# A triangle-update and expert block: everything behind the triangle product moved to a channel-major layout, in two halves

## The edit

Everything behind the triangle product is rewritten. The group is turned to channel-major once, right after the triangle product, and stays so (partition = one of 4 token slots x 32 channels). Weights then stand still and multiply a whole 512-column group in one product; biases are one number per partition, and go into ScalarE's sigmoid and one VectorE operation. The deviations come from ScalarE's square root. The first norm's inverse root is turned, spread by a product, and multiplied in. The second norm is not multiplied in: the experts get the centred value, the router's bias is multiplied by the deviation, the probabilities by its inverse, and the experts' bias is carried by writing the deviation over the first channel's row of each replica (that weight row now carries the bias; the other channels are taken against the first). The weights' three parts of 8 experts lie at a stride of 32 columns, so a turned group has 24 rows per token slot, and the spread product takes one slot's 24 rows. Three of eight products go to GpSimd. All is done in two halves of the tokens.

```diff
-        POOL_N = [0, 4]
+        POOL_N = [0, 2, 5]
...
+                sp.wait_ge(s_zf, 2 * p + 2)
                 for r in range(R):
...
+                        sp.dma_start(to[C * e:C * e + C, :],
+                                     triF[C * r:C * r + C, 2 * p * W:(2 * p + 2) * W]).then_inc(s_xr[p][r], 16)
+                if p % 2 == 0:
+                    continue
+                sp.wait_ge(s_sf, p // 2 + 1)
+                for q in (p - 1, p):
+                    for r in range(R):
+                        sp.wait_ge(s_xr[q][r], 16 * R)
+                        for g in (2 * q, 2 * q + 1):
+                            row = g % HG * C + E * r
+                            sp.dma_start(xrep(g, r)[0:P:C, :], stdF[p // 2][row:row + R, :]).then_inc(s_xd[q], 16)
...
+            def centred4(g):
...
+                pool.tensor_tensor(grid(square_home(g)), grid(col(tri, g)),
+                                   nmean[:, g * JG:(g + 1) * JG].unsqueeze(2).broadcast_to([P, JG, C]),
+                                   ALU.add).then_inc(s_cen, 1)
+            def residual(g):
+                triF_ready(pool, g)
+                pool.tensor_tensor(col(xi, g), col(xi, g), col(triF, g), ALU.add).then_inc(s_resp, 1)
+            def closed(g):
...
+                pool.tensor_tensor(col(xi, g), col(xi, g), col(xk, g), ALU.add).then_inc(s_x1, 1)
-            groups(pool, residual)
-            groups(pool, shifted)
-            xhat(0)
...
+            def out_gate(g):
+                act.wait_ge(s_g, g + 1)
+                act.activation(col(xk, g), ring_bank(("g", g)), ACT.Sigmoid, bias=lcp("og_b")).then_inc(s_gs, 1)
+            def tri_std(h):
+                act.wait_ge(s_tvar, HG * (h + 1))
+                act.activation(std[:, h * HN:(h + 1) * HN], ssum[:, h * HN:(h + 1) * HN], ACT.Sqrt,
+                               bias=eps[:, :], scale=1.0 / C).then_inc(s_tstd, 1)
+            def square_and_copy(g):
...
+                act.activation(col(ring, g % HG), ring_bank(("z", g)), ACT.Square).then_inc(s_q5, 1)
+                act.activation(col(triF, g), ring_bank(("z", g)), ACT.Copy).then_inc(s_zf, 1)
...
+            def spread_root(h):
+                pe.wait_ge(s_rf, h + 1)
+                wait(pe, s_ts, HG * h)
+                for g in range(HG):
+                    m = pe.matmul(ps[:, HELD + g, :], lcp("slot")[slot_rows(g), :], rootF[h][slot_rows(g), :],
+                                  start=True, stop=True)
+                m.then_inc(s_rb, 1)
+            def update(g):
...
+                pe.matmul(ring_bank(("u", g)), w4U[:, :], col(tri, g), start=True, stop=True).then_inc(s_u, 1)
+            def centre_x1(g):
...
+                pe.matmul(ring_bank(("z", g)), centre, col(xi, g), start=True, stop=True).then_inc(s_z, 1)
+            def variance(h):
...
+                for g in range(HG):
+                    m = pe.matmul(ring_bank(("var", h))[slot_rows(g), :], lcp("slot_mean"), col(ring, g),
+                                  start=True, stop=True)
...
+            for g in range(4, G):
+                turn_tri(g)
+            keep_warm(HELD, STAY_WARM)
+            turn_root(0)
+            spread_root(0)
...
-                    pe.matmul(ps[:, SPREAD[n % 4], :], selb[0:KW, n * P:(n + 1) * P],
-                              w3F[0:KW, bass.ds(g * W, W)], start=True, stop=True).then_inc(s_wb, 1)
+                    pe.matmul(ps[:, HELD + n % 4, :], selb[rows, h * P:(h + 1) * P], col(w3F, g)[rows, :],
+                              start=True, stop=True).then_inc(s_wb, 1)
...
-            split_selected(split_a[:, 0:R * C], split_b[:, 0:R * C], part_b[:, 0:R * C], bias4[:, :])
...
-                dve.tensor_tensor(v, v, gates[:, slot * W:(slot + 1) * W], ALU.mult).then_inc(s_u3, 1)
-                dve.wait_ge(s_res, g + 1)
-                dve.wait_ge(s_u3, g + 1)
-                dve.tensor_tensor(x1[:, bass.ds(g * W, W)], v, xi[:, bass.ds(g * W, W)], ALU.add).then_inc(s_x1, 1)
...
+            def tri_scaled(g):
...
+                dve.tensor_tensor(col(tri, g), ps[:, HELD + g % HG, :], col(triF, g), ALU.mult).then_inc(s_ts, 1)
+            def gated_update(g):
...
+                dve.scalar_tensor_tensor(out=col(xk, g), in0=ring_bank(("u", g)), scalar=cb[:, 0:1],
+                                         in1=col(xk, g), op0=ALU.add, op1=ALU.mult).then_inc(s_ug, 1)
...
-            scale_logits(0)
-            bias_logits(0)
```

More of the change, by code:

```diff
@@ L104, in bass_metaformer @@
         w1 = sb("w1m", R * F1)
[L105 to L113, removed]
+        w4U = sb("w4U", P)
+        w4in = sb("w4in", P)
+        cb = sb("cb", 1)
+        eps = sb("eps", 1)
+        selb = sb("selb", 2 * P, BF16)
+        ident_b = sb("ident_b", P, BF16)
         logit = sb("logit", N * E)
@@ L116, in bass_metaformer @@
         pair = sb("pair", 4 * N)
-        w3 = sb("w3", N * PARTS * E, BF16)
+        w3 = sb("w3", N * C, BF16)
         w3F = sb("w3F", N * N // R, BF16)
-        wcopy = sb("wcopy", 2 * W)
+        wcopy = sb("wcopy", 3 * W)
+        rootT = [sb(f"rootT{h}", W) for h in range(2)]
+        rootF = [sb(f"rootF{h}", W) for h in range(2)]
+        stdF = [sb(f"stdF{h}", W) for h in range(2)]
+        logitF = [sb(f"logitF{h}", W) for h in range(2)]
+        root5 = sb("root5", N)
+        warm_root = sb("warm_root", 1)
         def ecp(name):
@@ L181, in bass_metaformer @@
[L181 to L184, removed]
+             "remainder_ready", "part_ready", "second_picked", "second_weighed", "probabilities_scaled"))
+        s_wt = sem("weights_turned")
+        s_wf = sem("weights_F_ready")
+        s_xr = [[sem(f"replicated{p}_{r}") for r in range(R)] for p in range(G // 2)]
+        s_xd = [sem(f"std_replicated{p}") for p in range(G // 2)]
@@ L196, in bass_metaformer, with expert_half @@
         block = ctx.enter_context(nc.Block())
-        SPREAD = [2, 3, 6, 7]
         def prod(slot, n):
-            return (tri, triF)[slot][:, n * W:(n + 1) * W]
-        POOL_N = [0, 4]
+            return (work, prod1)[slot][:, n * W:(n + 1) * W]
+        POOL_N = [0, 2, 5]
         VECTOR_N = [n for n in range(2 * R) if n not in POOL_N]
-        VECTOR_UP_TO = [sum(n <= 2 * r + 1 for n in VECTOR_N) for r in range(R)]
-        POOL_UP_TO = [sum(n <= 2 * r + 1 for n in POOL_N) for r in range(R)]
+        def expert_half(n):
+            return n // R
@@ new lines, in bass_metaformer, with ring_bank, ring_wait @@
+        HELD = 4
+        BY_VECTOR = [1, 3]
+        def ring_bank(job):
+            return ps[:, RING.index(job) % 4, :]
+        def ring_wait(eng, job):
+            k = RING.index(job)
+            if k < 4:
+                return
+            kind, n = RING[k - 4]
+            if kind == "t":
+                if n in BY_VECTOR:
+                    eng.wait_ge(s_f4v, BY_VECTOR.index(n) + 1)
+                else:
+                    eng.wait_ge(s_f4, copied_by_scalar(n))
+                return
+            done = {"g": s_gs, "u": s_ug, "z": s_zf, "root": s_rf, "var": s_sf, "std": s_r5, "logit": s_lf,
+                    "turn": s_lg, "w": s_wf, "y": s_yf}[kind]
+            eng.wait_ge(done, n + 1)
@@ L239, in wait, with copied_by_scalar, triF_ready @@
+        def copied_by_scalar(g):
+            return sum(n <= g and n not in BY_VECTOR for n in range(G))
+        def triF_ready(eng, g):
+            if g in BY_VECTOR:
+                eng.wait_ge(s_f4v, BY_VECTOR.index(g) + 1)
+            else:
+                eng.wait_ge(s_f4, copied_by_scalar(g))
         def wait(eng, semaphore, value):
@@ L374, in _ @@
                         masked(turn * 2 + n, n, p)
-            pool.wait_ge(s_xi, 16)
+            def centred4(g):
+                pool.wait_ge(s_tmean, g // 2 + 1)
+                wait(pool, s_tvar, g - 3)
+                pool.tensor_tensor(grid(square_home(g)), grid(col(tri, g)),
[5 more added lines that the diff above has]
+            def closed(g):
+                pool.wait_ge(s_ug, g + 1)
+                pool.wait_ge(s_resp, g + 1)
+                pool.tensor_tensor(col(xi, g), col(xi, g), col(xk, g), ALU.add).then_inc(s_x1, 1)
             pool.wait_ge(s_trs, 4)
             pool.wait_ge(s_trd, 4)
-            def residual(g, slot):
-                pool.tensor_tensor(xi[:, bass.ds(g * W, W)], xi[:, bass.ds(g * W, W)],
-                                   tri[:, bass.ds(g * W, W)], ALU.add).then_inc(s_res, 1)
-            groups(pool, residual)
[L387 to L392, removed]
-            groups(pool, shifted)
+            for g in range(4):
+                centred4(g)
+            pool.wait_ge(s_xi, 16)
+            residual(0)
+            residual(1)
+            for g in range(4, G):
+                centred4(g)
+            residual(2)
+            closed(0)
+            residual(3)
+            closed(1)
+            closed(2)
+            closed(3)
+            residual(4)
+            residual(5)
+            residual(6)
+            closed(4)
```

(301 more changed lines are left out.)

577 lines of the change are left out of this document (193 added, 384 removed), and 6 rows, old and new, of the table RING.

## What the kernel has to compute

```
x = x + conv(ln(x))                         # ln over the 32 channels
t = x;  x = t + ffn(ln(t))

conv(z_raw):
  z = ln(z_raw)*ln1_w + ln1_b
  proj = (z@lrp_w.T + lrp_b) * mask * sigmoid(z@gate_w.T + gate_b)
  left, right = split(proj, 2)              # 32 channels each
  tri = einsum('ikc,jkc->ijc', left, right) # the triangle product
  go = sigmoid(tri@og_w.T + og_b)
  return tri + go*((ln(tri)*ln2_w + ln2_b)@op_w.T + out_bias)

ffn(t):                                     # 8 experts, the best 2 of a token
  p = softmax(t@router_w + router_b); top_p, top_i = top_k(p, 2)
  top_p = top_p / sum(top_p)
  return sum_k top_p[k] * (t@expert_w[top_i[k]] + expert_b[top_i[k]])
```

## Where the time went without the edit

| | |
|---|---|
| median of 3 runs (lowest to highest) | 190.43 us (187.69 to 191.78) |
| profiled execution: its time, its span | 187.8 us, 185.8 us |
| VectorE busy | 151.6 us, 82% of the span |
| TensorE busy; loading weights (overlaps) | 132.6 us, 71%; 88.3 us, 48% |
| GpSimd busy; ScalarE busy | 90.6 us, 49%; 75.4 us, 41% |
| chain that ended last | VectorE 41%, TensorE 38%, GpSimd 6%, issue 6%, ScalarE 4% |
| granted TensorE clock, mean | 0.917 |

### Profiler output for the unedited kernel

The page is one execution under the profiler, slowest core; times in us unless marked ns, Lnnn a source line. Parts: engine busy times, 40 slices in busy tenths (PEclk is TensorE's granted clock), DMA queues, the critical chain, the costliest instruction groups (busy, mean ns, idle before and its releaser), DMA issues.

```text
span 185.8 us, 2730 instructions
## 1 busy us (share of the span) xinstructions
PE 132.6 (71%) x874; PEld 88.3 (48%) x874; DVE 151.6 (82%) x266; ACT 75.4 (41%) x141; POOL 90.6 (49%) x75
## 2 busy tenths in 40 slices
PE   6648608397779799959999644171397778999972
PEld 2226406175569699949999634040242232311110
DVE  0899899968479159998799998999679999799981
ACT  3347533155612486312665656112333446422210
POOL 1140995537840695143543318249525834555530
PEclk9996975879999999996999999659669999999999
DMA  5996000000000000000000000798950397589412
GB/s 147 350 448 265 0 0 0 2 0 0 4 0 0 4 2 0 4 0 0 0 4 0 2 0 0 159 210 204 208 128 0 73 209 169 116 199 244 181 56 113
DMA packets 5532, 16.25 MB, mean 87 GB/s; under 512 B 1296, under 2 KB 1296, under 8 KB 5392
## 3 DMA queue, kind: packets, MB, share of 16 engines
q1 hardware_dynamic: 5520, 16.11, 30.9%
HBM read 5.62 MB, written 2.10 MB: 41 GB/s over the span
## 4 chain that ended last, share of the span: by engine, by line
DVE 41%; PE 38%; POOL 6%; issue 6%; ACT 4%; DMA 2%; POOLq 0%; DVEq 0%; ACTq 0%
PE ps L839 9%; PE ps L826 7%; POOL gates L353 4%; PE ps L712 4%; PE ps L759 3%; DVE stats L1066 3%; PE ps L757 3%; DVE tri L1212 3%; DVE stats L931 3%; DVE ring L976 3%; DVE lr L982 3%; PE ps L776 2%; PE ps L677 2%; DMA xk<-in_x_k 2%; PE ps L730 2%
## 5 line engine op out<-in xcount | busy, mean ns | idle before, releaser
L353 POOL TENSOR_TENSOR gates<-gates,late_sb 128x512 f32<-128x512 f32 x16 | 20.8, 1316 | 13.3 <-ACT gates L490 13.1
L826 PE MATMUL ps<-w3F,selb 96*128 96x512 bf16 (+1 forms) x64 | 21.5, 403 | 6.5 <-DVE triF L1212 3.2
L391 POOL TENSOR_TENSOR sq<-sq,cb 128x512 f32<-128x512 f32 x8 | 12.8, 1600 | 20.0 <-DVE sq L1088 20.0
L677 PE MATMUL ps<-w1m,ring 64*128 64x256 f32 x128 | 20.1, 465 | 1.5 <-DVE w1m L1003 0.8
L826 PEld LDWEIGHTS ps<-w3F,selb 96*128 96x128 bf16 x64 | 5.3, 100 | 27.0 <-DVE triF L1212 9.2
L677 PEld LDWEIGHTS ps<-w1m,ring 64*128 64x128 f32 x128 | 14.8, 235 | 5.3 <-issue 1.3
L982 DVE TENSOR_TENSOR lr<-ps,gates 128x512 f32<-128x512 f32 x16 | 10.9, 688 | 7.0 <-POOL gates L353 6.8
L608 ACT ACTIVATE wcopy<-ps 128x512 f32<-128x512 f32 x16 | 9.5, 595 | 16.5 <-PE ps L826 12.0
L662 PE MATMUL ps<-early_sb,ring 128*128 128x128 f32 x32 | 6.1, 322 | 13.4 <-DVE lr L982 10.8
L1066 DVE TENSOR_REDUCE stats<-gates 128x16 f32<-128x512 f32 x16 | 10.9, 680 | 5.4 <-ACT gates L524 5.2
L759 PE MATMUL ps<-w4m,triF 128*128 128x128 f32 x64 | 15.1, 320 | 0.0
(11 more groups left out here) (122 smaller groups left out, 330.3 us busy)
## 6 DMA issues: line engine op xcount, KB each, us to landing
xi<-ring SPq DMA_DIRECT2D x32, 128.0 KB, 2.3
xk<-ring SPq DMA_DIRECT2D x32, 128.0 KB, 2.3
xi<-in_x_i SPq DMA_DIRECT2D x1, 2048.0 KB, 13.0
out<-lr SPq DMA_DIRECT2D x8, 256.0 KB, 2.5
xk<-in_x_k SPq DMA_DIRECT2D x4, 256.0 KB, 5.6
xk<-in_x_k SPq DMA_DIRECT2D x2, 512.0 KB, 7.1
late_sb<-in_late SPq DMA_DIRECT2D x1, 874.5 KB, 8.9
early_sb<-in_early SPq DMA_DIRECT2D x1, 513.0 KB, 5.3
```

Source lines behind the costliest of these rows:

```text
L353: pool.tensor_tensor(v, v, m, ALU.mult).then_inc(s_gm, 1)
L391: pool.tensor_tensor(v, v, cb[:, :].unsqueeze(1).broadcast_to([P, JG, C]), ALU.add)\
L677: m = pe.matmul(ps[:, 4 * slot + 2 * p + b, q % 2 * 2 * F1:(q % 2 + 1) * 2 * F1], fring[rows, slot * W + q * P:slot * W + (q + 1) * P], w1 ...
L826: pe.matmul(ps[:, SPREAD[n % 4], :], selb[0:KW, n * P:(n + 1) * P], w3F[0:KW, bass.ds(g * W, W)], start=True, stop=True).then_inc(s_wb, 1)
```

## Expected

The prediction took the kernel before as bound by VectorE in fixed order, with TensorE beside it. From 190.4 us it took 17 ahead of the experts and 7 within them, gave 2 back, and forecast 168 us, range 158 to 182.

## Timing with the edit

The edit cost 6.0% of the run time.

The changed kernel takes 200.46 us (median; 197.55 to 202.58), the kernel before 189.94 us (187.49 to 191.78): a ratio of 1.060, 95% interval 1.0525 to 1.0684. It is slower. The ratios here compare the faster executions of each kernel alone, since some executions of a kernel are over 1.5% longer than its fastest. The profiled execution took 198.84 us with a span of 197.0 us.

What follows compares the result with a forecast made beforehand.

Steps and rivals of the forecast that it cites:

- a TensorE that idles more, at a lower clock: Whole kernel: 2 us given back in the sum, taking the forecast from 166 to 168 us.
- A group at 4.2 us instead of 4.7: Among the experts: VectorE from seven passes to six, GpSimd from two products to three, 3.8 us at 1272 ns.
- the forecast 7 us within the experts: Experts' stage: 43 us instead of 50, from shorter groups with less routing in between.
- 17 us ahead of the experts: Between triangle product and experts: 17 us less VectorE work, first expert product near 118 us, a gain of 17 us.
- x1 would be whole near 104 us: Ahead of the experts: GpSimd's 24 passes, about 32 us, become the limit; x1 whole near 104 instead of 109.
- The second part: From whole x1 to first expert product: variance, root, logits, two turns, three roundings, about 13 us; first product near 118.
- the loss as possible: GpSimd and VectorE slow each other, turn chain repeats per half, half clock doubles it: experts near 138, 195 us; slower 0.07.

## Review

### Why the forecast of a gain was wrong

**Main cause: TensorE's clock among the experts.** The change let each spread product read only its token slot's 24 rows, where the kernel before read 96. From 135 us to the end the granted clock was 0.58 of 2.4 GHz, mostly at the lower of its two levels, against 0.97 before; eight products of the experts' sums took 1.87 us instead of 0.99 where it was low, a group there 7.4 us instead of 4.7, and the stage 59.3 us instead of 47.5. With the same spreads reading all 128 rows through a matrix that is zero outside the slot, and nothing else changed, the clock was 0.94 over the stage, the sums took 0.99 us, the stage 47.5 us, and the kernel 186.1 us instead of 200.5. That one form of product turned a gain of about 2% into a loss of 6%.

The Trainium skill's page "TensorE: Matmul & The Clock Gate", section "Part 1: The HAM clock gate", says that the clock is granted by how busy TensorE has been lately. The traces here do not bear out the busy time that a profile shows: 16.58 us of 20 at 0.59 with 24 rows, 16.27 at 1.00 with 128. By the Trainium skill's section "Part 3: Packing small matmuls" of the same page, products on different row groups run beside each other, which is the gain that the 24 rows were good for. The trace agrees: four spreads took 0.40 us at a high clock, against 1.04 with 128 rows. Where four could start together it was worth 0.6 us, and it cost the clock.

**The forecast's step that failed here.** It put 2 us into its sum for a TensorE that idles more, at a lower clock. The price was 11.8 us, all in the experts' stage, and came off when the spreads alone were changed. Idle time does not explain it: with a dummy product of 128 rows ahead of every spread TensorE was busy 18.26 of 20 us, still at 0.59, and the kernel took 216.0 us. Dummies in the first group alone left it at 201.4 us. What it is in the 24-row products that keeps the clock down, their few rows or that they run beside each other, was not settled; products by other numbers of rows were not tried. Nor do they fix the clock: with dummies in every group it rose to 0.94 after 40 us.

**A group at 4.2 us instead of 4.7** was forecast from one VectorE pass fewer and a third product on GpSimd at 1.27 us. With the clock given back a group took 5.15 us, longer than before. The chain that ended last runs in it over TensorE (3.5 us) and VectorE (1.1), as it did before (3.9 and 0.7), and not over GpSimd: the passes that the forecast counted were not what a group waits for. So the forecast 7 us within the experts did not come either: at a clock of 0.94 the stage took 47.5 us, as before. What 24-row spreads would give at that clock no run shows.

**17 us ahead of the experts** was the largest term, and almost none of it came: the first expert product at 135.30 us, before 135.73. The load did fall as estimated: from 62 us to the first product VectorE was busy 43.2 us instead of 61.5. But the load did not set the start. The term had two parts. The first said that x1 would be whole near 104 us, paced by GpSimd's 24 passes. It was whole at 117.3, and GpSimd stood idle for 13.19 us on the way. The second half's gates stood behind the first half's logits on ScalarE, and its updates behind the first half's routing on VectorE. With gates, updates and closings moved ahead of the routing (and 128-row spreads), x1 was whole at 106.1: the work had become short enough, and the fixed order held it back. GpSimd was not the limit there either; it idled 7.32 us ahead of the second half's closings. With the gates alone moved, the kernel took 196.7 us; its executions (192.3 to 200.8 us) overlap those of the changed kernel (197.6 to 202.6).

The second part gave 13 to 14 us from a whole x1 to the first product. It took 18.0 us, and the wait was again one of order. Of the routing weights the first product needs the first half's alone. On VectorE their rounding stands behind the second half's deviations and first maximum, on ScalarE behind the second half's logits, so the chain runs from the whole x1 (117.3) over those logits (copied by 128.09) to the first product; VectorE idled 7.92 us for it (118.77 to 126.69), though GpSimd had weighted the first half's second choice by 119.70 and nothing else was missing for the first half's next step. From the first half's logits on VectorE to the first product it took 32.5 us (102.85 to 135.30), before 25.2 (110.53 to 135.73). With x1 early it took 20.3 us, but there that order made the first half's logits 8.3 us later and put its probabilities behind the second half's logits. That the first half waits for the second is read from the traces; no run kept the first half clear of it, so how early the experts could start stays open.

With 128-row spreads and the early order together the kernel took 181.6 us, not 168: of the 17 us ahead of the experts 7.0 came (first product at 128.73), of the 7 us within them nothing (47.4 us).

The forecast named the loss as possible, at 195 us and a chance of 0.07: a chain of turns and copies that repeats for each half, and TensorE at half clock. It placed it ahead of the experts, which were to start near 138. They started at 135.30, and the loss came behind that, so its time was near the measured one in part by luck.

### What to carry to other kernels

Before narrowing a product to fewer rows for concurrency, look at the granted clock around it and test the narrow form by itself: a saving of 0.6 us a time can cost every other product of the stage its speed. When work is taken off a busy engine and the next event does not move, read who releases it; here the freed engines stood idle behind a fixed order. When work is done in halves, look on every engine for a step of the second half that stands ahead of one of the first. Size a chain of steps that wait for each other by its own start and end in the trace before, not by the load of the engines that it passes through.

### What the runs showed of the hardware

- TensorE's granted clock depended on the form of the spread products: from the first expert product to the last addition it was 0.58 to 0.76 in four kernels with 24-row spreads, 0.93 and 0.94 in two with 128 rows, and 0.97 with 96. TensorE's busy share did not tell them apart (16.58 us of 20 at 0.59, 16.27 at 1.00).
- 64 dummy products of 128 rows, one ahead of each 24-row product, did not restore it for 40 us (0.53 from 135 to 155 us, 0.59 from 155 to 175), and then it rose to 0.94.
